# A low-rank adapter inside its dense product, a merged head product and three convolution banks, in a fused layer on 8 cores

## What was changed

- Head: the router's 8 columns and the adapter's 128 become one product of 136 columns (`wlow`), whose adapter weights are loaded ahead of the dense weights; the dense weights come in four loads instead of two, and the dense product goes through them in that order. The gates are found with `max_index` and multiplied onto the adapter's columns before they are turned; before, the gates were turned and multiplied after. 26 holding products at the start instead of 20, and 6 instead of 18 after the router.
- Convolution start: the first four projections use the banks psG, psH0, psH1, psG, the next two psH0 and psH1; each waits for the taps of the one three before it.
- Second dense product: the 32 columns of the low-rank A are copied ahead of W2's columns in `c2wt`, so the first bank's product gives `[low rank | first 320 columns]`, and the second the other 192. The low-rank result is then turned on TensorE.
- Norm: the mean of squares on GpSimd; two small steps on VectorE fewer, ScalarE and VectorE swap halves in the rounding. In the second quantiser one reduction is folded into its neighbours.
- The last product, its scaling and the store are split at column 320 instead of 256.

```diff
+X2_COLS = ((0, 320), (320, DM - 320))
...
-WARM_START, WARM_LOAD = 20, 18
+WARM_START, WARM_LOAD = 26, 6
...
+        psV = [psG if c < NBC and c % 3 == 0 else psH[(c - 1) % 3 if c < NBC else c % 2] for c in range(NBC + NQ)]
...
             sy.dma_start(xT[:], x_t).then_inc(x_loaded, 16)
-            for half in range(2):
-                rows_ = slice(half * KT // 2, (half + 1) * KT // 2)
-                sy.dma_start(cwt[:, rows_, :], cond_wt[:, rows_, :]).then_inc(cwt_loaded[half], 16)
-            sy.dma_start(cat_[:], cond_at).then_inc(cat_loaded, 16)
+            sy.dma_start(wlow[:, :, NE:], cond_at).then_inc(cat_loaded, 16)
+            for k in range(KT):
+                sy.dma_start(cwt[:, k, :], cond_wt[:, k, :]).then_inc(cwt_loaded[k], 16)
...
-            pool.wait_ge(norm_steps, 4)
+            pool.wait_ge(ssqf_done, 1)
+            GP.tensor_scalar(fst[:, 15:16], fst[:, 0:1], 1.0 / DM, 1e-6, ALU.mult, ALU.add).then_inc(rmsf_done, 1)
+            pool.wait_ge(ssqf_done, 2)
+            pool.wait_ge(rmsf_done, 1)
+            GP.tensor_scalar(fst[:, 1:2], fst[:, 14:15], 1.0 / DM, fst[:, 15:16], ALU.mult, ALU.add).then_inc(rmsf_done, 1)
+            pool.wait_ge(rmsf_done, 2)
             GP.tensor_tensor(fst[:, 2:3], fst[:, 1:2], r_col[:, 1:2], ALU.pow).then_inc(rmsf_done, 1)
-            pool.wait_ge(rmsf_done, 1)
-            GP.tensor_scalar(fst[:, 12:13], fst[:, 2:3], 1.0 / QMAX, 1.0, ALU.mult, ALU.mult).then_inc(rmsf_done, 1)
...
-            A(lowt[:], psS[1][0:RL, 0:P], ACT.Copy, scale=0.5).then_inc(lowt_done, 1)
+            A(lowt[:], psT[0:RL, 0:P], ACT.Copy, scale=0.5).then_inc(lowt_done, 1)
...
+            dve.wait_ge(crt_loaded, 16)
+            V.tensor_copy(wlow[:, :, 0:NE], crt[:]).then_inc(crt_put, 1)
...
+            V.max(rt["best"][:], logit).then_inc(route, 1)
+            after(3)
+            V.tensor_tensor(st["diff"][:], rt["best"][:, 1:2], rt["best"][:, 0:1], ALU.subtract).then_inc(route, 1)
+            V.max_index(index8[:], rt["best"][:], logit).then_inc(route, 1)
+            after(5)
+            V.tensor_copy(rt["place"][:], index8[:]).then_inc(route, 1)
+            dve.wait_ge(route_exp, 1)
+            V.tensor_scalar(st["den"][:], st["e"][:], 1.0, None, ALU.add).then_inc(route, 1)
+            after(7)
+            V.reciprocal(st["w1"][:], st["den"][:]).then_inc(route, 1)
+            after(8)
+            V.tensor_tensor(st["w2"][:], st["e"][:], st["w1"][:], ALU.mult).then_inc(route, 1)
+            V.tensor_scalar(rt["gate1"][:], ramp[:], rt["place"][:, 0:1], st["w1"][:], ALU.is_equal, ALU.mult).then_inc(route, 1)
+            after(9)
+            V.tensor_scalar(rt["gate2"][:], ramp[:], rt["place"][:, 1:2], st["w2"][:], ALU.is_equal, ALU.mult).then_inc(route, 1)
+            after(11)
+            V.tensor_tensor(rt["gate"][:], rt["gate1"][:], rt["gate2"][:], ALU.add).then_inc(route, 1)
+            after(12)
+            V.scalar_tensor_tensor(gated[:], psS[0][:, NE:NE + P].rearrange("p (e r) -> p e r", e=NE), 2.0,
+                                   rt["gate"][:].unsqueeze(2).to_broadcast([P, NE, RC]), ALU.mult, ALU.mult
+                                   ).then_inc(gated_done, 1)
...
-            V.max(rt["best"][:], logit).then_inc(route, 1)
...
-            V.tensor_tensor(rt["gate"][:], rt["gate1"][:], rt["gate2"][:], ALU.add).then_inc(route, 1)
...
-            V.tensor_copy(gexp[:], rt["gate"][:].unsqueeze(2).to_broadcast([P, NE, RC])).then_inc(gexp_done, 1)
...
-            V.tensor_tensor(Hg[:], psT[:, 0:SEQ], lows[:], ALU.mult).then_inc(hg_done, 1)
+            V.tensor_copy(Hg[:], psT[:, 0:SEQ]).then_inc(hg_done, 1)
...
+            dve.wait_ge(lora_steps, 2 * NL - 1)
+            V.tensor_copy(c2wt[:, :, 0:RL], lat_sel[:]).then_inc(lat_put, 1)
...
+            dve.wait_ge(low_ready, 1)
+            V.tensor_copy(low_tok[:], psX[0][:, 0:RL]).then_inc(low_kept, 1)
...
-            def mean_square(half):
+            def weighted(half):
+                cols = slice(X2_COLS[half][0], sum(X2_COLS[half]))
                 dve.wait_ge(ssqf_done, half + 1)
-                if half:
-                    dve.wait_ge(norm_steps, 1)
-                V.tensor_scalar(fst[:, 1:2] if half else fst[:, 15:16], fst[:, 14:15] if half else fst[:, 0:1], 1.0 / DM,
-                                fst[:, 15:16] if half else 1e-6, ALU.mult, ALU.add).then_inc(norm_steps, 1)
-
-            def weighted(half):
-                cols = slice(half * DM // 2, (half + 1) * DM // 2)
-                V.tensor_tensor(x3[:, cols], psX[half][:, 0:DM // 2], rms_s[:, cols], ALU.mult).then_inc(norm_steps, 1)
-                dve.wait_ge(norm_steps, 3 * half + 2)
+                at = 0 if half else RL
+                V.tensor_tensor(x3[:, cols], psX[half][:, at:at + X2_COLS[half][1]], rms_s[:, cols], ALU.mult).then_inc(norm_steps, 1)
+                dve.wait_ge(norm_steps, 2 * half + 1)
                 V.tensor_reduce(fst[:, 10 + half:11 + half], x3[:, cols], AX.X, ALU.max, apply_absolute_value=True
                                 ).then_inc(norm_steps, 1)
 
             for half in range(2):
-                mean_square(half)
                 weighted(half)
+            dve.wait_ge(norm_steps, 4)
+            V.tensor_scalar(fst[:, 3:4], fst[:, 10:11], fst[:, 11:12], 1.0 / QMAX, ALU.max, ALU.mult).then_inc(norm_steps, 1)
+
+            dve.wait_ge(norm_steps, 5)
+            dve.wait_ge(rmsf_done, 3)
+            V.tensor_scalar(fst[:, 5:6], fst[:, 3:4], fst[:, 2:3], 1e-8, ALU.mult, ALU.max).then_inc(norm_steps, 1)
             dve.wait_ge(norm_steps, 6)
-            V.tensor_tensor(fst[:, 3:4], fst[:, 10:11], fst[:, 11:12], ALU.max).then_inc(norm_steps, 1)
-
+            V.reciprocal(fst[:, 13:14], fst[:, 5:6]).then_inc(norm_steps, 1)
             dve.wait_ge(norm_steps, 7)
-            dve.wait_ge(rmsf_done, 2)
-            V.tensor_scalar(fst[:, 5:6], fst[:, 3:4], fst[:, 12:13], 1e-8, ALU.mult, ALU.max).then_inc(norm_steps, 1)
+            V.tensor_tensor(fst[:, 4:5], fst[:, 13:14], fst[:, 2:3], ALU.mult).then_inc(norm_steps, 1)
             dve.wait_ge(norm_steps, 8)
-            V.reciprocal(fst[:, 13:14], fst[:, 5:6]).then_inc(norm_steps, 1)
-            dve.wait_ge(norm_steps, 9)
-            V.tensor_tensor(fst[:, 4:5], fst[:, 13:14], fst[:, 2:3], ALU.mult).then_inc(norm_steps, 1)
-            dve.wait_ge(norm_steps, 10)
-            V.tensor_scalar(x3[:, DM // 2:DM], x3[:, DM // 2:DM], fst[:, 4:5], ROUND, ALU.mult, ALU.add).then_inc(x3_high, 1)
+            V.tensor_scalar(x3[:, 0:DM // 2], x3[:, 0:DM // 2], fst[:, 4:5], ROUND, ALU.mult, ALU.add).then_inc(x3_low, 1)
...
+            V.tensor_scalar(fst[:, 6:7], fst[:, 9:10], fst[:, 10:11], 1e-8 * QMAX, ALU.max, ALU.max).then_inc(h_steps, 1)
             product(2)
             greatest(2)
-            dve.wait_ge(h_steps, 3)
-            V.tensor_reduce(fst[:, 6:7], fst[:, 9:12], AX.X, ALU.max).then_inc(h_steps, 1)
             dve.wait_ge(h_steps, 4)
-            V.tensor_scalar(fst[:, 8:9], fst[:, 6:7], 1.0 / QMAX, 1e-8, ALU.mult, ALU.max).then_inc(h_steps, 1)
+            V.tensor_scalar(fst[:, 8:9], fst[:, 11:12], fst[:, 6:7], 1.0 / QMAX, ALU.max, ALU.mult).then_inc(h_steps, 1)
...
-            pe.wait_ge(crt_loaded, 16)
+            pe.wait_ge(cat_loaded, 16)
+            pe.wait_ge(crt_put, 1)
             for k in range(KT):
-                M(psS[0][:, 0:NE], xT[:, k, :], crt[:, k, :], start=k == 0, stop=False)
+                M(psS[0][:, 0:NE + P], xT[:, k, :], wlow[:, k, :], start=k == 0, stop=False)
             pe.wait_ge(route, 2)
-            M(psS[0][:, 0:NE], keep_src[0:1, :], lang_row[:], start=False, stop=True).then_inc(logits_done, 1)
+            M(psS[0][:, 0:NE + P], keep_src[0:1, :], lang_row[:], start=False, stop=True).then_inc(logits_done, 1)
             keep_awake(WARM_LOAD)
+
+            def dense(k, banks):
+
+                pe.wait_ge(cwt_loaded[k], 16)
+                for o in banks:
+                    M(psC[o][:, 0:SEQ], cwt[:, k, o * P:(o + 1) * P], xT[:, k, :], start=k == 0, stop=False)
+
+            for k in range(KT - 1):
+                dense(k, range(KT))
+            dense(KT - 1, range(0, 2))
             pe.wait_ge(consts, 7)
+            pe.wait_ge(gated_done, 1)
+            turn(psT[:, 0:SEQ], gated[:].rearrange("p e r -> p (e r)"), ident[:]).then_inc(gated_turned, 1)
+            dense(KT - 1, range(2, KT))
             pe.wait_ge(head_loaded, HEAD_LOADS)
-            turn(psT[:, P:P + 2], hrow[:], ident[0:2, 0:2])
+            turn(psO[:, 3 * P:3 * P + 2], hrow[:], ident[0:2, 0:2])
             pe.wait_ge(label_ready, 1)
-            M(psT[:, P + 2:P + 2 + NL], keep_src[0:1, :], lab_row[:], start=True, stop=True).then_inc(label_done, 1)
-            def dense(half, banks):
-
-                pe.wait_ge(cwt_loaded[half], 16)
-                for o in banks:
-                    for k in range(half * KT // 2, (half + 1) * KT // 2):
```

(94 more changed lines are left out.)

63 lines of the change are left out of this document (23 added, 40 removed).

## The program it belongs to

```python
# head: dense product + routed adapter
base = einsum('btd,od->bto', x, W)                       # 512 x 512
logits = einsum('btd,ed->bte', x, Wr) + one_hot(lang) * 5.0
topw, topi = top_k(logits, 2); weights = softmax(topw)
gates = sum(one_hot(topi, 8) * weights[..., None], -2)
h = einsum('btd,erd->bter', x, A)                        # 128 low-rank columns
h = base + 2.0 * einsum('bter,bte,eor->bto', h, gates, B)
# mamba: in-projection, causal convolution of 4 taps, scan, gated norm, out-projection
proj = h @ in_proj_w.T
hBC = silu(conv1d(pad(hBC), conv_w) + conv_b)
...
x = x + normed @ out_proj_w.T
# second dense product with a low-rank term, rank 32, A chosen by the label
y = einsum('bsi,oi->bso', x, W2) + 0.5 * (x @ lora_A[label]) @ lora_B.T
# 8-bit quantised feed-forward
y = y * rsqrt(mean(y * y) + 1e-6) * rms_w
q, s = quant(y)                                          # s = max|y| / 127
g, u = (q @ Wgq.T) * s * wsg, (q @ Wuq.T) * s * wsu
q2, s2 = quant(silu(g) * u)
out = x + (q2 @ Wdq.T) * s2 * wsd
```

## Where the time went without the edit

| what | value |
|---|---|
| time, median of 3 runs | 275.19 us (274.07 to 276.2) |
| the profiled execution's own time | 276.29 us |
| its span, slowest core (core 4) | 274.6 us |
| spans of the 8 cores | 269.7 to 274.6 us |
| PE busy | 266.3 us (97%) |
| DVE busy | 210.6 us (77%) |
| ACT busy | 132.2 us (48%) |
| POOL busy | 82.4 us (30%) |
| DMA moved | 74.37 MB, mean 271 GB/s |
| chain that ended last | PE 89%, DVE 7%, ACT 2%, issue 1% |

### One profiled run, no edit

How to read it: one execution, slowest core, us unless ns; L and a number is a source line. 1 busy time by engine, 2 the same in 40 slices (tenths; PEclk the granted TensorE clock), 3 DMA queues, 4 the chain that set the end, 5 groups by cost and what they waited for, 6 DMA issues and landing times.

```text
span 274.6 us, 5093 instructions; the slowest of 8 cores (269.7 to 274.6 us)
## 1 busy us (share of the span) xinstructions
PE 266.3 (97%) x1895; PEld 210.1 (77%) x1897; DVE 210.6 (77%) x535; ACT 132.2 (48%) x274; POOL 82.4 (30%) x126
## 2 busy tenths in 40 slices
PE   8999899999999999999999999999999999999895
PEld 6799798988787878777787878787878777546444
DVE  2313789999799959887986989699969998633494
ACT  1017444876546357355735372636365556522220
POOL 1005241035343250508352223413360512200150
PEclk9999999999999999999999999999999999999999
DMA  6999999999999999999999999999999990405101
GB/s 101 357 302 345 320 347 322 347 333 322 297 308 291 310 309 315 260 364 303 318 338 269 301 316 371 316 368 312 361 320 329 369 236 8 153 0 199 54 1 38
DMA packets 30376, 74.37 MB, mean 271 GB/s; under 512 B 19715, under 2 KB 20143, under 8 KB 23439
## 3 DMA queue, kind: packets, MB, share of 16 engines
q1 hardware_dynamic: 30055, 73.82, 89.0%
q0 software_dynamic: 144, 0.20, 0.3%
q10 hardware_dynamic: 152, 0.02, 0.0%
HBM read 69.33 MB, written 0.37 MB: 254 GB/s over the span
## 4 chain that ended last, share of the span: by engine, by line
PE 89%; DVE 7%; ACT 2%; issue 1%; POOL 0%; DVEq 0%; ACTq 0%
PE psH L1000 22%; PE psG L1000 22%; PE psO L1076 18%; PE psY L1048 6%; DVE cv L722 3%; PE psS L1027 3%; PE psO L957 3%; PE psT L1039 3%; PE psH L1076 3%; PE psH L978 1%; ACT cv L508 1%; PE psH L1214 1%; PE psY L1166 1%; PE psS L1166 1%; DVE us L908 1%
## 5 line engine op out<-in xcount | busy, mean ns | idle before, releaser
L1000 PE MATMUL psH<-hT,wq 128*128 128x128 f32 x640 | 74.9, 275 | 1.8 <-DVE cv L722 1.8
L1000 PEld LDWEIGHTS psH<-hT,wq 128*128 128x128 f32 x640 | 73.0, 192 | 2.4 <-DVE cv L722 2.4
L722 DVE SCALAR_TENSOR_TENSOR cv<-psH,cw,cv 128x127 f32<-128x127 f32 (+2 forms) x240 | 63.1, 338 | 4.2 <-ACT cv L508 4.2
L1000 PE MATMUL psG<-hT,wq 128*128 128x128 f32 x512 | 61.4, 278 | 0.0
L1000 PEld LDWEIGHTS psG<-hT,wq 128*128 128x128 f32 x512 | 58.4, 192 | 3.2 <-issue 3.2
L508 ACT ACTIVATE cv<-psH,cb,cw 128x128 f32<-128x128 f32 x80 | 30.1, 457 | 55.1 <-PE psH L1000 55.1
L1076 PE MATMUL psO<-wo,xn 128*128 128x512 f32 x112 | 51.1, 598 | 0.0
L392 POOL TENSOR_TENSOR sq<-sq 128x256 f32<-128x256 f32 x15 | 11.8, 786 | 101.2 <-ACT sq L544 101.2
L737 DVE TENSOR_TENSOR_SCAN LM<-psS,keep_gt 128x512 f32<-128x512 f32 x32 | 37.2, 1203 | 0.0
L1076 PEld LDWEIGHTS psO<-wo,xn 128*128 128x128 f32 x112 | 20.1, 190 | 19.8 <-issue 15.2
L538 ACT ACTIVATE xn<-xg,ncol 128x128 f32<-128x128 f32 x64 | 20.4, 389 | 26.8 <-DVE xg L761 26.8
(11 more groups left out here) (219 smaller groups left out, 255.8 us busy)
## 6 DMA issues: line engine op xcount, KB each, us to landing
wq<-in_w SPq DMA_DIRECT2D x36, 1024.0 KB, 10.9
wo<-out_w SPq DMA_DIRECT2D x16, 1024.0 KB, 13.8
raw<-w_gate_up SPq DMA_DIRECT2D x11, 512.0 KB, 15.0
raw<-w_down SPq DMA_DIRECT2D x4, 704.0 KB, 14.8
gu_s<-ws_dram SPq DMA_DIRECT2D x1, 1408.0 KB, 6.0
cwt<-cond_wt SPq DMA_DIRECT2D x2, 512.0 KB, 7.9
c2wt<-cond_wt SPq DMA_DIRECT2D x1, 1024.0 KB, 4.9
guT<-q_raw SPq DMA_TRANSPOSE x22, 14.8
```

Of the source, the lines that this page charges most:

```text
L722: V.scalar_tensor_tensor(cv[c % 2][:, i, back_:SEQ], psH[c % 2][:, i * P:i * P + SEQ - back_], cw[:, QT * c + i, k:k + 1], cv[c % 2][:, i, ...
L1000: last = M(ps[:, t * P:(t + 1) * P], wq[i % W_SLOTS][:, k, t * P:(t + 1) * P], hT[:, k, :], start=k == 0, stop=k == KT - 1)
```

## Measured

Change in run time: -1.2%.

The change takes 271.4 us, the median of 7 runs (271.15 to 273.7), against 275.19 us for the kernel before in the same session: 3.8 us less. The ratio is 0.988, with a 95% interval of 0.984 to 0.991. The profiled execution is the longest of the seven, 273.7 us, and its slowest core is core 2. In some executions, of either kernel, the cores of a die show a lower granted clock (down to 0.81) and the time is several per cent longer: the ratios leave these out, the medians count every execution, and of the run with the head rows turned first only the others are told.

A forecast was written before the change was run, and what follows sets the result against it. The prediction took TensorE, busy for 97% of the span, to bound the kernel; head 2.0, convolution start 2.2 and end 0.7 us sum to 4.9, so 275.2 becomes 270.3 us, range 266.5 to 272.5.

The forecast's parts named there:

- Head, 2.0 us predicted: Head of the slowest core: fewer holding products and a merged adapter product start the first projection 2.0 us earlier than 21.16 us.
- twelve holding products fewer: Head, after the router: twelve fewer holding products at 0.22 us each save 2.6 us on the slowest core.
- six more at the start: Head, opening: six more holding products cost 1.3 us.
- the adapter's own product saved: Head: the adapter's product of 1.04 us goes into the router's, which was estimated to grow by 0.4 us.
- A gain from an earlier full pace: Head: without the pause of the narrow router products, full pace may come earlier; no gain was counted for it.
- Convolution start, 2.2 us predicted: First projection to 47.11 us, 25.9 us long: a third bank lets TensorE run through, worth 2.2 us.
- a way to less: Weight tiles, whose landing leads their use by a few us: the gain is smaller if they do not follow.
- End, 0.7 us predicted: End: the adapter's 1.03 us product goes, the second bank shortens, a 0.17 us maximum leaves the chain; 0.7 us in all.
- The way to slower: First two projections: with fewer holding products half pace lasts through both, 3.6 us more each, giving about 277.5 us; slower 0.04.

## Afterwards

### Why the prediction was right in sum and off in its terms

**The outcome, and its main cause.** The kernel went from 275.19 to 271.4 us. Most of it is the head on the slowest core: the first projection of the core that starts last moved from 21.00 to 17.75 us, 3.3 us. Before, that core ran at half pace from its first holding product (a product on a constant tile that only keeps TensorE busy) to 16.7 us, and its 18 later holding products alone took 3.95 us. Now it has six, at full pace, in 0.83 us; its dense product starts at 9.96 us instead of 12.23, the adapter's own product of 1.04 us is gone, and half pace comes back only from about 11 to 14.5 us.

Shown by the runs: with the third bank put back to two, so that only head and end were new, the kernel still took 272.43 us, against 276.31 for the kernel before in that session. The executions show it too: in that session ten of 13 of the kernel before had a slowest core of 274.4 to 275.1 us and took 276.15 to 276.82 us, two had no core above 272.3 and took 273.84 and 274.07; in the profiled execution the two cores of that length (274.4 and 274.6 us) are those that were at half pace from the first holding product on. The end gives 0.7 us (26.75 to 26.04 us in the middle of the cores). The third bank adds about 1 us between the medians of the kernels with two and three banks, and 0.9 us in one session, where the change with only its dense weights in two loads again took 271.51 us.

**The range and the direction.** 270.3 us was predicted, 266.5 to 272.5; 271.4 us lies in it, faster by 1.2% by the ratio. That the sum held is in part luck: the head gave more than its term and the third bank less.

**Head, 2.0 us predicted: the size was off, and its reason.** The sum counted twelve holding products fewer (2.6 us saved), six more at the start (1.3 us lost) and the adapter's own product saved. On the latest core the six cost nothing, 4.45 us before and 4.48 now, as the opening now ends at full pace; the later ones save 3.1 us, of which 2.1 go into waiting for dense weights. A gain from an earlier full pace was named and not counted, and it came in on the slowest core. Cores that were at full pace before gained little: the earliest start was 16.18 us and is 15.97. On six of eight cores the first projection now starts within 0.1 us of the landing of its weight tile, at 15.92 to 16.64 us.

Which part of the head did it was tested one by one. The counts of holding products alone in the kernel before: 275.9 us, 1.000 of its time, nothing. Counts and load order: 275.71 us, 0.999, nothing. The head rows turned ahead of the dense product again, in the change: seven starts of eight by 17.03 us, as with the change, though the rows had landed by then and nothing waited for them. The old counts in the change: 272.21 us, with one core at half pace until 13 us. What is left, by elimination and not built alone, is the router and adapter in one product of 136 columns, where there were narrow products of 8, with the gates' order and the order of the dense product that came with it.

In the kernel before with new counts and load order, TensorE was at a granted clock of 1.00, paused 1.65 us for dense weights, and went on at 0.50; with the merged product and the same counts a pause of 1.55 us left it at 1.00. Over all runs with the new counts, a single pause of 0.8 to 1.65 us for loads, ahead of the dense product or within it, brought four of five cores to half pace with the narrow products and none of 21 with the merged one, and more than 1.7 us of pauses came on nine of 16 cores with the narrow products, on five of 40 with the merged one. It is not a sure thing: a pause of 2.1 us in the change still brought one core to half pace, and single cores keep the pace through 2.1 us without the merged product. On TensorE's waits for a load the Trainium skill, "TensorE: Matmul & The Clock Gate", section "HAM oscillation — how this bites in real kernels", says that a wait for a load between blocks of products can throttle TensorE again, so that the next block starts cold; the granted clock of 0.50 after waits of 1.49 and 1.65 us agrees.

**Convolution start, 2.2 us predicted: the step that failed.** The step was that a third bank lets TensorE run through from the first projection to the first product of the scan's rows. The mechanism is right: alone in the kernel before, the third bank took this stretch from 26.0 to 23.4 us on the slowest core, and the time to 273.41 us. But head and bank were added, and they don't add. The prediction said that weight tiles lead their use by a few microseconds, named this as a way to less, and then spent that lead twice. With the change the second tile lands at 20.1 to 23.3 us and is wanted at about 20; before, it landed at 19.0 to 20.6, and its load is issued 1.2 to 2.2 us later now. So the median stretch is 24.62 us, not 23.4, and the middle behind it, up to the turn of the summed rows, which ran in 200.7 us, takes 201.37. By median cores the third bank shortens the stretch by 1.65 us (26.27 with two banks to 24.62) and 0.7 of that is paid back in the middle: 1.0 us net, not 2.2. Waiting for one tile is not the fault: when the second and third projection left out their own weights and read a tile that had long landed, the kernel took 271.35 us, since the wait moved to later tiles and to the scan's rows.

**End, 0.7 us predicted: right in size, by a path that the sum held only in part.** 0.7 us measured between the medians, and as much or more on each of the 8 cores. The second dense product up to the norm's squares became 1.4 us shorter on the slowest core's chain (6.17 to 4.78 us), and the norm from there to the turn of its result 0.7 us longer (2.94 to 3.63), which the sum put at nothing.

**The way to slower, 277.5 us by half pace through the first two projections: did not come,** but something like it did once: on the slowest core of the profiled execution a wait of 2.9 us for the second tile dropped the pace, and that projection took 5.47 us, where 3.84 us is full pace behind a wait. That core's span was 271.7 us, the next longest 269.9, and the execution was the longest of seven.

### What to carry to other kernels

Before adding the gains of two stages in a row, check what both of them lean on: here a start 3 us earlier and a stretch 2.6 us shorter both drew on the same lead of the weight tiles, which landed no earlier, and in fact later, than before. For a time that is the slowest of 8 cores, compare the cores first: a milestone that differs by 5 us between them is worth more than a saving that all share. And a gain in a stage that is tried alone, in the old kernel, says little of what it is worth on top of the rest.

### What the runs showed of the hardware that was not expected

- TensorE's pace at the opening differs by core in one and the same execution: in the kernel before, the same 20 holding products took 3.73 to 4.45 us. The holding product of 256 columns takes 0.22 us at half pace and, in runs of 18 at full pace, 0.12 (2.14 us for 18). With 20 in the opening, on some cores all 20 ran at half pace (4.45 us); with 26, the six holding products behind the router took 0.83 us, full pace, on all 56 cores of the change and the six runs that have 26.
- The granted clock doesn't show this: on core 4 of the kernel before it reads 1.00 from the start, while its 18 later holding products take 3.95 us. The pace of a known product was the safer sign. The Trainium skill, "TensorE: Matmul & The Clock Gate", section "Seeing it yourself", warns that the clock gate's events in a trace have been seen to be unreliable; this trace agrees.
- A pause costs more than its length when the pace drops after it: 2.85 us of waiting and 1.6 us more in the projection behind it (5.47 us for 3.84) on one core of the change, 3.73 and 1.6 us on another in the run with the head rows turned first.
